# Order of work in the later layers of an eight-core transformer kernel: openings and tails of attention halves, ternary stage and expert search

## The diff under test

It changes the order of calls in the blocks of TensorE, ScalarE and VectorE; no call's work is altered.

- In `a1`, `take_max` of the second four pairs stands ahead of the fourth `exponent`, and the first `turn_max` ahead of two `max_scores`.
- In `a2` and `a3` all `max_scores` of half 1 come after the last `weigh` of half 0, in a new function `open_maxima`, with half 0's tail between them; the fifth precedes the loop and the last three are in its first steps. `turn_max` of the second four pairs follows step 3 instead of step 2.
- The order of `a2`'s first loop is written out, with half 1's `turn` and `query` in its middle.
- At the end of `a2`, `turn_heads`, `turn_out` and `project_out` of half 1 stand between the opening steps of `a3`. The ternary stage's steps of both halves stand between later maxima.
- In `f1` the expert search (`choose_nearest`) of half 0 follows the second unit's product and heads instead of the first unit's product.

```diff
--- before.py
+++ after.py
@@ -2012,10 +2012,12 @@
         if g % 2 and g > 1:
             self.weigh(pe, t, g // 2 - 1)
 
-    def scalar_step(self, act, t, g):
-
+    def scalar_step(self, act, t, g, early=False):
+
+        if g == 3 and early:
+            self.take_max(act, t, 1)
         self.exponent(act, t, g)
-        if g == 3:
+        if g == 3 and not early:
             self.take_max(act, t, 1)
         if g == 6:
             self.take_values(act, t, 0)
@@ -2507,39 +2509,39 @@
         a1.max_scores(pe, 0, 3)
         keys2.tensor_keys(pe)
         keys2.tensor_values(pe)
+        a1.turn_max(pe, 0, 0)
         a1.max_scores(pe, 0, 4)
         a1.max_scores(pe, 0, 5)
-        a1.turn_max(pe, 0, 0)
-        a1.warm(pe, 0, 2)
+        a1.warm(pe, 0, 1)
         a1.max_scores(pe, 0, 6)
         pe.wait_ge(keys2.k_taken, 1 + keys2.rope)
         pe.wait_ge(keys2.v_copied, 1)
 
 
-        def switch(a, m):
-
-            a.weigh(pe, 0, 3)
-            if m < 5:
-                a.max_scores(pe, 1, m)
+        def open_maxima(a):
+
+            a.max_scores(pe, 1, 0)
+            a.place(pe, 1, 1)
+            a.max_scores(pe, 1, 1)
             a.turn_heads(pe, 0, 0)
-            if m < 6:
-                a.max_scores(pe, 1, m + (m < 5))
-                a.warm(pe, 1, 4)
+            a.max_scores(pe, 1, 2)
+            a.turn_heads(pe, 0, 1)
+            a.max_scores(pe, 1, 3)
+            a.warm(pe, 1, 1)
+            a.turn_out(pe, 0)
+            a.warm(pe, 1, 2)
+            a.project_out(pe, 0)
+            a.warm(pe, 1, 2)
             a.turn_max(pe, 1, 0)
+            a.max_scores(pe, 1, 4)
             a.warm(pe, 1, 2)
-            if m < 7:
-                a.max_scores(pe, 1, 6)
-            a.turn_heads(pe, 0, 1)
 
         def second_loop(a, g):
 
             a.tensor_step(pe, 1, g)
-            if g == 0:
-                a.max_scores(pe, 1, 7)
-                a.turn_out(pe, 0)
-            if g == 1:
-                a.project_out(pe, 0)
-            if g == 2:
+            if g < 3:
+                a.max_scores(pe, 1, 5 + g)
+            if g == 3:
                 a.turn_max(pe, 1, 1)
 
         for g in range(PAIRS):
@@ -2558,7 +2560,14 @@
 
 
         for g in range(PAIRS):
-            second_loop(a1, g)
+            a1.tensor_step(pe, 1, g)
+            if g == 0:
+                a1.max_scores(pe, 1, 7)
+                a1.turn_out(pe, 0)
+            if g == 1:
+                a1.project_out(pe, 0)
+            if g == 2:
+                a1.turn_max(pe, 1, 1)
             if g == 5:
                 f1.turn(pe, 0)
...
@@ -2607,27 +2616,25 @@
         a2.max_scores(pe, 0, 6)
 
 
-        for g in range(PAIRS):
-            a2.tensor_step(pe, 0, g)
-            if g == 0:
-                a2.max_scores(pe, 0, 7)
-            if g == 1:
-                a2.turn(pe, 1)
-            if g == 2:
-                a2.turn_max(pe, 0, 1)
-                a2.query(pe, 1)
-            if g == 3:
-                a2.place(pe, 1, 0)
-            if g == 4:
-                a2.place(pe, 1, 1)
-                a2.max_scores(pe, 1, 0)
-            if g == 5:
-                a2.max_scores(pe, 1, 1)
-            if g == 6:
-                a2.max_scores(pe, 1, 2)
-            if g == 7:
-                a2.max_scores(pe, 1, 3)
-        switch(a2, 4)
+        a2.scores(pe, 0, 0)
+        a2.max_scores(pe, 0, 7)
+        for g in range(1, 4):
+            a2.scores(pe, 0, g)
+        a2.warm(pe, 0, 3)
+        a2.weigh(pe, 0, 0)
+        a2.turn_max(pe, 0, 1)
+        a2.turn(pe, 1)
+        a2.warm(pe, 1, 1)
+        a2.query(pe, 1)
+        a2.scores(pe, 0, 4)
+        a2.scores(pe, 0, 5)
+        a2.weigh(pe, 0, 1)
+        a2.scores(pe, 0, 6)
+        a2.weigh(pe, 0, 2)
+        a2.scores(pe, 0, 7)
+        a2.place(pe, 1, 0)
+        a2.weigh(pe, 0, 3)
+        open_maxima(a2)
 
 
         for g in range(PAIRS):
@@ -2635,50 +2642,51 @@
             if g == 6:
                 f2.turn(pe, 0)
             if g == 7:
+                a2.turn_heads(pe, 1, 0)
                 f2.multiply(pe, 0)
         a2.weigh(pe, 1, 3)
-        a2.turn_heads(pe, 1, 0)
+
+
+        a3.warm(pe, 0, 2)
+        a3.turn(pe, 0)
+        a3.warm(pe, 0, 1)
         a2.turn_heads(pe, 1, 1)
-
-
-        a2.warm(pe, 1, 4)
-        a3.turn(pe, 0)
-        a2.turn_out(pe, 1)
         a3.query(pe, 0)
-        a2.project_out(pe, 1)
-        a2.warm(pe, 1, 5)
+        a3.warm(pe, 0, 4)
         a3.place(pe, 0, 0)
         a3.place(pe, 0, 1)
-        a3.warm(pe, 1, 2)
-        for g in range(4):
-            a3.max_scores(pe, 0, g)
-        a3.warm(pe, 0, 4)
+        a3.max_scores(pe, 0, 0)
+        a2.turn_out(pe, 1)
+        a3.max_scores(pe, 0, 1)
+        a3.warm(pe, 0, 1)
+        a2.project_out(pe, 1)
+        a3.max_scores(pe, 0, 2)
+        a3.warm(pe, 0, 1)
+        a3.max_scores(pe, 0, 3)
+        a3.warm(pe, 0, 5)
+        a3.turn_max(pe, 0, 0)
         a3.max_scores(pe, 0, 4)
         a3.max_scores(pe, 0, 5)
-        a3.turn_max(pe, 0, 0)
-        a3.warm(pe, 0, 2)
-        f2.turn(pe, 1)
+        a3.warm(pe, 0, 1)
 
 
         for g in range(PAIRS):
             a3.tensor_step(pe, 0, g)
-            if g == 0:
+            if g == 1:
+                f2.turn(pe, 1)
+                a3.max_scores(pe, 0, 6)
+            if g == 2:
                 f2.multiply(pe, 1)
-                a3.max_scores(pe, 0, 6)
-            if g == 1:
                 a3.max_scores(pe, 0, 7)
-            if g == 2:
-                a3.turn(pe, 1)
             if g == 3:
                 a3.turn_max(pe, 0, 1)
+            if g == 4:
+                a3.turn(pe, 1)
+            if g == 5:
                 a3.query(pe, 1)
-            if g == 5:
-                a3.place(pe, 1, 0)
-                a3.place(pe, 1, 1)
-            if g >= 6:
-                a3.max_scores(pe, 1, 2 * g - 12)
-                a3.max_scores(pe, 1, 2 * g - 11)
-        switch(a3, 4)
+        a3.place(pe, 1, 0)
+        a3.weigh(pe, 0, 3)
+        open_maxima(a3)
 
 
         for g in range(PAIRS):
...
@@ -2731,23 +2739,14 @@
         keys2.scalar_values(act)
         a1.take_max(act, 0, 0)
 
-        def open_second(a, g):
-
-            if g == 1:
-                a.copy_turned(act, 1)
-            if g == 3:
-                a.stack(act, 1, 0)
-            if g == 4:
-                a.stack(act, 1, 1)
-
         for g in range(PAIRS):
-            a1.scalar_step(act, 0, g)
+            a1.scalar_step(act, 0, g, early=True)
         a1.take_values(act, 0, 1)
         a1.take_max(act, 1, 0)
 
 
         for g in range(PAIRS):
-            a1.scalar_step(act, 1, g)
+            a1.scalar_step(act, 1, g, early=True)
             if g == 0:
                 a1.take_out(act, 0)
             if g == 5:
@@ -2777,45 +2776,48 @@
         a2.take_max(act, 0, 0)
 
 
-        for g in range(PAIRS):
-            a2.scalar_step(act, 0, g)
-            open_second(a2, g)
-        a2.take_values(act, 0, 1)
-        a2.take_max(act, 1, 0)
+        def open_second(a):
+
+            a.stack(act, 1, 0)
+            a.take_values(act, 0, 1)
+            a.stack(act, 1, 1)
+            a.take_out(act, 0)
+            a.take_max(act, 1, 0)
+
+        for g in range(4):
+            a2.exponent(act, 0, g)
+        a2.take_max(act, 0, 1)
+        a2.copy_turned(act, 1)
+        for g in range(4, PAIRS):
+            a2.exponent(act, 0, g)
+            if g == 5:
+                a2.take_values(act, 0, 0)
+        open_second(a2)
 
 
         for g in range(PAIRS):
             a2.scalar_step(act, 1, g)
-            if g == 0:
-                a2.take_out(act, 0)
             if g == 6:
                 f2.copy_turned(act, 0)
+        a3.copy_turned(act, 0)
         a2.take_values(act, 1, 1)
-
-
-        a3.copy_turned(act, 0)
-        a2.take_out(act, 1)
         a3.stack(act, 0, 0)
         a3.stack(act, 0, 1)
+        a2.take_out(act, 1)
         a3.take_max(act, 0, 0)
-        f2.copy_turned(act, 1)
 
 
         for g in range(PAIRS):
             a3.scalar_step(act, 0, g)
-            if g == 2:
+            if g == 1:
+                f2.copy_turned(act, 1)
+            if g == 4:
                 a3.copy_turned(act, 1)
-            if g == 5:
-                a3.stack(act, 1, 0)
-                a3.stack(act, 1, 1)
-        a3.take_values(act, 0, 1)
-        a3.take_max(act, 1, 0)
+        open_second(a3)
 
 
         for g in range(PAIRS):
             a3.scalar_step(act, 1, g)
-            if g == 0:
-                a3.take_out(act, 0)
             if g == 5:
                 f3.copy_turned(act, 0)
         f3.exponent(act, 0)
@@ -2875,10 +2877,10 @@
 
         for e in range(f1.E):
             f1.vector_step(dve, 0, e)
-            if e == 0:
-                f1.choose_nearest(chain, dve, 0)
             if e in (0, 1):
                 a1.take_heads(chain, dve, 1, e)
+            if e == 1:
+                f1.choose_nearest(chain, dve, 0)
             if e == 3:
```

(70 more changed lines are left out.)

## The program it belongs to

```python
x = x + L0_xattn(layernorm(x), ctx);  x = x + L0_ffn(layernorm(x))   # 32 experts, capacity
x = x + L1_xattn(layernorm(x), ctx);  x = x + L1_ffn(layernorm(x))
x = x + L2_xattn(layernorm(x), ctx);  x = x + L2_ffn(layernorm(x))
x = x + L3_xattn(layernorm(x), ctx);  x = x + L3_ffn(layernorm(x))

def xattn(x, ctx):                       # L2 also rotates q and k and is causal
    q, k, v = heads(x @ Wq.T), heads(ctx @ Wk.T), heads(ctx @ Wv.T)
    attn = softmax(where(mask, q @ k.T / sqrt(8), -inf))
    return merge(attn @ v) @ Wo.T + bo

def L1_ffn(x):                           # nearest of 8 experts
    xn = rms_norm(x, scale)
    ids = argmin(dist2(xn, centroids), axis=-1)
    for e in range(8):
        a, g = split(xn @ up_w[e], 2)
        out = where(ids == e, (a * silu(g)) @ down_w[e], out)
    return out + x

def L2_ffn(x):                           # ternary weights
    xn = layernorm(x) * ln_gamma + ln_beta
    beta = mean(abs(weight)); w_q = clip(round(weight / (beta + EPS)), -1, 1)
    gamma = max(abs(xn));     xq = clip(xn * 128 / gamma, -128 + EPS, 128 - EPS)
    return (xq @ w_q) * (gamma * beta / 128)

def L3_ffn(x):                           # best 4 of 16 experts
    topv, topi = top_k(-dist2(x, keys) + x @ rw.T + rb, 4)
    h = gelu(x @ w1[e].T + b1[e])        # for all 16 experts
    return sum over the 4 of softmax(topv) * (h @ w2[e].T + b2[e])
```

## Baseline

| what | value |
| --- | --- |
| time, median of 3 runs | 421.73 us (420.68 to 423.98) |
| time of the profiled execution | 425.93 us |
| its span on the slowest core | 423.6 us (all cores 414.0 to 423.6) |
| mean granted TensorE clock of the cores | 0.966 to 0.983 |
| TensorE busy (matmul / weight load) | 88% / 65% |
| VectorE / ScalarE / GpSimd busy | 59% / 61% / 34% |

### One profiled run, no edit

One profiled execution on the slowest core, in us unless ns is written; L12 is line 12 of the kernel. 1 busy time (PEld: TensorE's weight loads), 2 busy tenths in 40 slices (PEclk: granted clock), 3 DMA queues, 4 the chain that ended last, 5 costly groups with the idle time before them and its releaser, 6 DMA issues. The chain is left out here.

```text
span 423.6 us, 9272 instructions; the slowest of 8 cores (414.0 to 423.6 us)
## 1 busy us (share of the span) xinstructions
PE 371.5 (88%) x3298; PEld 273.6 (65%) x3298; DVE 251.5 (59%) x805; ACT 260.2 (61%) x602; POOL 145.7 (34%) x302
## 2 busy tenths in 40 slices
PE   3597999999998987999997998898888598999996
PEld 1373566665664643578895656887654256999996
DVE  5883777777777733359475753777474855332122
ACT  5174887887886884686764557324453256775763
POOL 7456273573452110539975531240012000000000
PEclk9598999999999999999999999999699989999999
DMA  6423546356457400650201597121400000000000
GB/s 172 129 78 76 141 125 188 105 161 160 135 152 177 176 2 5 147 237 2 74 2 55 115 309 283 39 74 20 182 0 2 2 2 2 2 2 2 9 1 6
DMA packets 39781, 37.60 MB, mean 89 GB/s; under 512 B 3717, under 2 KB 36664, under 8 KB 38712
## 3 DMA queue, kind: packets, MB, share of 16 engines
q1 hardware_dynamic: 39736, 37.01, 29.8%
HBM read 29.78 MB, written 7.21 MB: 87 GB/s over the span
## 5 line engine op out<-in xcount | busy, mean ns | idle before, releaser
L701 DVE TENSOR_REDUCE a_nmax<-bank 128x2 f32<-128x512 f32 x128 | 82.6, 687 | 30.5 <-PE bank L417 29.9
L636 ACT ACTIVATE a_probs<-bank 128x512 f32<-128x512 f32 x128 | 70.1, 609 | 16.2 <-PE bank L440 15.5
L417 PE MATMUL bank<-ks,qs 96*128 96x256 bf16 x256 | 49.7, 275 | 5.6 <-DMA ks<-a_k_dram 4.8
L440 PE MATMUL bank<-qs,ks 128*128 128x256 bf16 x256 | 49.2, 276 | 2.2 <-ACT qs L604 2.2
L2239 PE MATMUL bank<-xnT,expert_weights 128*128 128x128 f32 x384 | 50.9, 277 | 0.0
L2239 PEld LDWEIGHTS bank<-xnT,expert_weights 128*128 128x128 f32 x384 | 46.5, 192 | 0.7 <-issue 0.4
L1863 DVE TENSOR_REDUCE h_nmax<-bank 128x2 f32<-128x512 f32 (+1 forms) x48 | 29.5, 641 | 14.5 <-PE bank L1848 10.2
L458 PE MATMUL bank<-a_probs,vaug 128*32 128x256 f32 x512 | 35.1, 393 | 2.4 <-ACT a_probs L636 2.4
L1713 POOL TENSOR_SCALAR h_wide<-h_st 128x1 f32<-128x1 f32 x14 | 2.8, 202 | 97.7 <-DVE h_st L1707 97.6
L1929 ACT ACTIVATE own_probs<-bank 128x512 f32<-128x512 f32 (+1 forms) x48 | 26.3, 561 | 15.3 <-PE bank L1918 15.1
L440 PEld LDWEIGHTS bank<-qs,ks 128*128 128x128 bf16 x256 | 21.0, 97 | 18.4 <-ACT a_probs L636 7.4
(11 more groups left out here) (333 smaller groups left out, 777.1 us busy)
## 6 DMA issues: line engine op xcount, KB each, us to landing
expert_weights<-in_f_weights SPq DMA_DIRECT2D x8, 1024.0 KB, 11.4
expert_weights<-in_f_weights SPq DMA_DIRECT2D x8, 792.0 KB, 6.7
ks<-a_k_dram SPq DMA_DIRECT2D x32, 96.0 KB, 4.0
expert_weights<-in_f_weights SPq DMA_DIRECT2D x4, 768.0 KB, 11.2
qs<-a_q_dram SPq DMA_DIRECT2D x14, 192.0 KB, 3.3
a_k_dram<-a_parts SPq DMA_DIRECT2D x8, 192.0 KB, 2.1
a_q_dram<-a_parts SPq DMA_DIRECT2D x7, 192.0 KB, 2.1
ks<-a_k_dram SPq DMA_DIRECT2D x6, 192.0 KB, 3.2
```

Source lines behind the costliest of these rows:

```text
L417: i = pe.matmul(bank[:, t * S:(t + 1) * S], q[:, t * P:(t + 1) * P], k, start=True, stop=True)
L440: i = pe.matmul(bank[:, t * S:(t + 1) * S], k[:, t * P:(t + 1) * P], q, start=True, stop=True)
L636: act.activation(probs[:, h % (2 * QUARTER), :], c.psum[SCB[(H * b + h) % len(SCB)]][:, :], ACT.Exp, scale=SCALE).then_inc(exp_done, 1)
L701: dve.tensor_reduce(nmax[:, h // 8, :, h % 8], c.psum[MAXB[h % 2]][:, :].rearrange("p (t k) -> p t k", t=2), AXX, ALU.max, negate=True).th ...
```

## Expected

The prediction took TensorE to be bound less by its work than by its in-sequence order, with transposes waiting on VectorE holding up score products: 421.7 - 4.5 - 1.2 - 0.6 = 415.4 us, range 410.5 to 421.0.

## Measured

The edit cost 0.62% of the run time.

The changed kernel takes 427.54 us (median of 15 runs, 423.80 to 438.34) against 424.89 us for the kernel before in the same runs: a ratio of 1.0062, 95% interval 1.0033 to 1.0090. It is slower by about 0.6%, where 1.5% faster was forecast. The forecast was counted from 421.73 us, the median of three runs; fifteen runs give 424.89, so 3.2 of the 12.1 us between 415.4 and 427.54 lie in the figure that it started from. Ratios, and the mean core spans given further on, leave out slow runs, in which one die is over 1% longer at a lower granted clock or the time is over 1.5% above the kernel's fastest. The profiled execution took 426.70 us; its slowest core is core 1 (the kernel before was shown on core 5).

A forecast was written before the change was run, and what follows sets the result against it.

The forecast's parts named there:

- The step that failed: Four L1721 transposes, 293 to 359 us: of 6.9 us waiting for LayerNorm and quantised rows, 4.5 us counted as saved.
- The first part of the step: Reordered maxima and tail: ternary rows ready when TensorE turns them, and the next attention's opening starts sooner; not sized separately.
- 0.74 for one stretch of the second attention: Mean granted clock of TensorE between 294 and 307 us, where it idles 2.26 of 13.00 us.
- The strongest way to the other side: First maxima of two attentions, no longer under scores, expose some 5 us of VectorE; TensorE idles at lower clock; near 425 us.
- a result within 1%: Whole kernel: time within 1% of the kernel before, chance 0.28; faster by over 1% 0.63, slower 0.09.
- the later expert search: Nearest-expert stage: the 1.98 us stretch can hold the next up-products and part of a down-product; 1.2 us saved.
- the early copies of the maxima: Earlier attention, each half: copying ahead of the fourth exponential takes part of a 0.59 us copy off the path; 0.6 us together.

## Afterwards

### Why the prediction was wrong

All figures are medians over the eight cores of one traced execution of each kernel, counted behind the first exponential of the first own attention on each core, if nothing else is said. The change moves that mark: counted from the first reduction of that attention's maxima, which it leaves alone, the exponential starts at 6.74 instead of 6.40 us, so the changed order stands 0.3 us worse against the old one than the figures say.

**The main cause of the slower result is the granted clock.** The changed kernel reaches the end at 186.2 us, the kernel before at 182.5: 3.7 us. It runs 22.2 us at half of TensorE's full clock (1.2 instead of 2.4 GHz), the kernel before 13.7. With unused products put into TensorE's waits no half clock is left in either order, and the changed order ends at 179.4 and the old one at 178.9. So the half clock costs the changed order 6.8 us and the old one 3.6: that makes 3.2 of the 3.7 us, and the order itself 0.5, or 0.9 with the moved mark. The times show the first part: the changed kernel takes 1.0062 of the time before (1.0033 to 1.0090), and the same order with filled waits 0.9961 (0.9928 to 0.9994), so without half clock it isn't slower than the kernel before. The Trainium skill, "TensorE: Matmul & The Clock Gate", section "HAM oscillation — how this bites in real kernels", reckons the loss as half of the time at half clock, which gives an estimate of 11.1 us for 22.2. The measured 6.8 us is less, and decides; that TensorE also waits for others in these stretches may be why, which no run here tests.

**How much the order itself costs is less certain.** The 0.5 to 0.9 us are of one execution each, and the times don't settle it: the old order with filled waits takes 0.9896 of the time before (0.9818 to 0.9973, three runs), so filling wins about 1.0% in both orders. The span of a core, averaged over all runs, falls by 5.3 us in the changed order (421.98 to 416.69) and by 3.8 in the old one (418.60 to 414.85). By these spans the changed order is 3.9 us longer than the old one (421.98 and 418.13). With filled waits it is still 1.8 us longer, or 2.3 if each order is set against the kernel before beside it. So the order's own share lies between 0.9 and 2.3 us, and the rest is half clock that the old order didn't have.

**The place of the worst fall is a wait that the change made.** It moved the last three maxima into the first steps of the second loop and the transpose of the second four maxima one step later. There TensorE waited 0.96 us for VectorE and 0.77 us for ScalarE's copy (before the change for the copy alone, 0.81 us); then the clock was half for 10.2 us, over the end of the loop and the start of the last expert stage. Seven unused products in these two waits alone took that away: the loop from first to last exponential fell from 9.5 to 7.5 us, the stretch behind it from 67.9 to 66.2. With the old order of that second half put back the clock also stayed up there, and the end came at 181.0. The change didn't take unused products away on the whole: the trace of the changed kernel has 39 of them, that of the kernel before 36. The old order isn't safe there either: with the early parts alone on it, three of eight cores had 6.8 us of half clock at that place. The Trainium skill, "TensorE: Matmul & The Clock Gate", section "A second HAM failure mode: psum-queue depth-cycling", tells of a kernel in which frequent short idle times between groups of matmuls make the clock swing; the trace agrees that short ones can be enough, with waits of 0.96 and 0.77 us ahead of 10.2 us at half clock.

**The step that failed: of the 6.9 us that TensorE waits for rows, 4.5 were counted as saved at the end.** With the clock held up in both orders this term has the other sign: the changed order ends 0.9 us later, counted from the first reduction, though its early parts (expert search and copies) had won 1.3 before the second own attention, so the moved maxima, tails and ternary steps cost 2.2 us instead of saving 4.5. The first part of the step held: `a3` started 4.6 us sooner (88.1 instead of 92.7), 1.6 us of that from the early parts. But a wait that is shortened counts only as far as the same chain sets the end, and the second half of `a3` has its own chain: output addition, ternary normalising and quantising of half 1, then transpose, query, placing. The forecast moved the start of half 0 and took half 1 along. VectorE had those ternary steps behind the maxima of half 0, so half 1's normalising started only 1.3 us sooner (94.7 instead of 96.0) and its first exponential no sooner at all (108.6 in both). Two runs split this: with half 1's old order put back, at an unchanged place of the rows, the exponential came at 107.5; with the ternary steps also moved ahead the normalising started at 92.9 and the exponential came at 106.2. That last order took 0.9926 of the time before (0.9886 to 0.9965), so part of the head start can be kept when the ternary chain moves along.

At full clock the changed order starts `a3` 3.5 us ahead of the old one, and the first exponential of its half 1 comes 0.3 us behind (105.7 and 105.4). The way from the one to the other takes 18.64 instead of 14.76 us, 3.9 more. Of these 2.6 are the late rows (their normalising starts 5.93 instead of 3.31 us behind the start of `a3`), and 1.3 the way from there to the exponential (12.72 instead of 11.45 us), where the first maxima of half 1 now stand behind half 0's loop, with half 0's tail between them. The sum of TensorE's waits was thus a poor measure. Waits on one line (the transposes of rows) fell from 6.9 to 3.6 us, and waits on another (the transposes of maxima) rose from 0.2 to 3.7.

**The low clock was seen in the profile but not priced.** The forecast quoted 0.74 for one stretch of the second attention and counted nothing for the clock. That stretch did run at 1.00 afterwards, but the stretch of `a3`'s opening fell from 1.00 to 0.79, and the one after its second loop's wait to 0.51. The strongest way to the other side, some 5 us of exposed maxima and TensorE idle at a lower clock, ending near 425 us, named two of the right parts, and a result within 1%, which 1.0062 is, had been given a chance of 0.28. The result is 427.54 us, with other weights: at full clock the late ternary rows, which it didn't name, cost 2.6 us and the longer way with the exposed maxima 1.3, together a little more than the 3.5 us of early start; the half clock cost 5.3 us over the runs and 6.8 in the trace.

**Of the early parts one was sized about right and one won nothing.** Forecast were 1.2 us for the later expert search and 0.6 us for the early copies of the maxima. From the last exponential of the first own attention to the first of the second took 32.5 instead of 34.0 us, so the search won 1.5. The first own attention itself, from the first reduction of its maxima to its last exponential, took 26.1 instead of 26.0 us. Its loops became 0.2 us shorter and its opening 0.3 us longer: the maxima are turned sooner, but two more score products for maxima now stand between that and the first scores, for which ScalarE waits 1.68 instead of 0.83 us. Alone on the kernel before, these parts left 1.3 us at the end of the trace, counted from the first reduction, which the times can't tell from nothing (0.9976, 0.9934 to 1.0017).

Left open: what exactly makes the clock fall. The runs show that filling a wait removes the fall behind it, not which property of the wait counts. Falls also come and go where nothing was edited. The trace of the changed kernel has one of 3.4 us in the second loop of `a2` on all eight cores; with seven products added much later, in `a3`, two of eight cores have it. The falls at the first half's loop of `a3` differ by core from 3.4 to 17.1 us in that same kernel. So half clock read from one execution is a sample, and the sizes above that rest on it are as uncertain.

### To carry to other kernels

Before an order is changed, follow each consumer back to its own inputs: an earlier start of one half is worth nothing if the next half waits for a chain that stayed where it was. Look at the granted clock behind every new wait of TensorE, and count what a fall costs in the dense stage that follows, not only the wait; where waits can't be removed, unused products into a bank that is free at that time can keep the clock up. When two orders are compared, compare them also with the clock held up, or the order is blamed or praised for the clock, and count from a mark that lies ahead of every edit.

### What the hardware showed

- Two waits of 0.96 and 0.77 us, with one 0.23 us product between them, stood ahead of 10.2 us at half clock; TensorE was busy 10.39 of 10.40 us there. Busy work didn't bring the clock back at once.
- With no half clock the eight cores agree to 0.1 us from the first own exponential to the end (179.4 to 179.5 in the changed order with filled waits); with it the kernel before spreads from 181.1 to 184.1 us.
- Thirty added products of 128x512 that nobody reads made the kernel before shorter: 178.9 instead of 182.5 us behind the first own exponential, 0.9896 of its time (three runs).
